# Attention's position scores: two 64-row products side by side in place of one block-diagonal product

## The chip, the cores and the metric

The kernel runs on one core of a Trainium2 chip. The metric is the device time of one execution in microseconds; before the change it is 788.4 us, the median of three runs (787.51 to 788.71). Engines: PE is the matrix engine (TensorE), PEld its weight loads, DVE the vector engine, ACT the scalar engine, POOL GpSimd, SP the queue that issues most DMAs.

## The reference

A small two-layer model on 32 examples of 68 tokens (36 image patches, 32 text tokens) of 256 features: embedding, an attention with relative positions, a quantised feed-forward with a depthwise convolution, a second attention without softmax, and a layer of eight experts of which each token uses one. The change is in the first attention, with 8 heads of 32 features:

```python
q = xh @ Wq + bq
k = xh @ Wk + bk
v = xh @ Wv + bv
p = pe @ Wp                                                    # same for every example
content = jnp.einsum('bqhd,bkhd->bhqk', q + u_bias, k)
pos_score = jnp.einsum('bqhd,khd->bhqk', q + v_bias, p)        # the product that is changed
pos_score = _rel_shift(pos_score)
score = (content + pos_score) / jnp.sqrt(jnp.float32(e))
attn = jax.nn.softmax(score, axis=-1)
ctx = jnp.einsum('bhqk,bkhd->bqhd', attn, v).reshape(b, s, e)
```

The shift pads each row of position scores with a zero in front and reads the padded block again with another row length.

## The kernel before, in words

Features lie on partitions, in two chunks c of 128 (four heads each); tokens lie on the free axis. All of it is float32. A product of 4-byte numbers leaves two records on PE and two weight loads on PEld in the trace.

The first attention goes over 32 batches (one example each) in a software pipeline written out by hand. The function `batches` (L382) runs steps s and calls, in a fixed order per engine, each part for batch s minus its own distance. On PE the order of a step is: content scores of batch s-4 (L1522), the step's "first" projections (L1577, L1573), transposes of the probabilities of s-5 (L1545), values of s-5 turned to tokens (L1530), position scores of s (L1554), transposed context of s-6 (L1538), context product of s-5 (L1562), the "second" projections. Projections of queries and keys work on groups of four batches, so the steps have a pattern of four: one makes the masked keys, which DVE spreads with four instructions per chunk (L1096), one or two make queries (ACT, L766 and L767) or the output projection (DVE, L1091).

Around the position scores: PE writes them into PSUM banks 2 and 3 and counts `at_posps`. ACT copies both banks in one instruction to `posp` (L757) and counts `at_posp`, for which PE's next position product waits. SP sends `posp` to DRAM with rows of 69 numbers (L454) and reads it back shifted with rows of 68 into `poss` (L447). Four steps later DVE adds `poss` to the content scores in banks 4 and 5 (L1075), takes the maximum of each row (L1080), POOL subtracts it (L568), ACT takes the exponent (L735), PE transposes it, ACT copies that (L751) and the values (L740), and PE forms the context (L1562). ACT's order in a step is: exponent, queries, L751, L740, L757, transposed context (L745).

The position weights `pbd` are block-diagonal: for each chunk, 128 rows (four heads of 32 features) by 276 columns (four heads of 69), zero outside a head's own block. One product of 128 rows per chunk thus gives the scores of four heads, chunk c into bank 2 + c. `GN` is the 272 tokens of a group, `SP1` is 69, `HC` is 4.

Of the kernel before, what the change touches and what calls it, by code (L numbers as in the profile page):

```python
# [31 lines left out]
ALU = mybir.AluOpType  # L32
# [6 lines left out]
S = S_IMG + S_TXT  # L39
NTOK = B * S  # L40
D = 256
C = D // P
# [10 lines left out]
TAB = S_TXT + 2  # L53
H, DH = 8, 32
HC = H // C
DEEP = 4
SCORE_LAG = 4
LAG = 6
SHIFTS = 3
SP1 = S + 1  # L60
FF = 1024
FJ = FF // P
GB = 4
# [27 lines left out]
def wait(e, sem, v):  # L91

    if isinstance(v, int) and v <= 0:
        return
    e.wait_ge(sem, v)


def program(nc, a, out):

    ctx = ExitStack()  # L100
    with ctx:
        def sb(name, shape, dt=F32):
            return ctx.enter_context(nc.sbuf_tensor(name, shape, dt))
# [33 lines left out]
        def last_experts():  # L137
            return Region(moe_w, (E - 2) * WE, E * WE)
# [13 lines left out]
        bo0 = sb("bo0", [P, C])  # L152
        hmask = sb("hmask", [P, HC])
        bproj = sb("bproj", [P, C])
# [13 lines left out]
        r = last_experts()  # L168
        patches = r.take([EG, KP, EGN])
        r = Region(tm_t, 0, TILES * D)  # L170
# [5 lines left out]
        r = Region(yT_t, 0, C * NTOK)  # L176
# [4 lines left out]
        r = Region(moe_w, RAW_SLOT * WE, (RAW_SLOT + 1) * WE)  # L181
# [22 lines left out]
        r = Region(tm_t, 0, TILES * D)  # L204
        kbd = [r.take([C, GB, HC * S]) for _ in range(2)]
        r = Region(moe_w, HEAD_SLOT * WE, (HEAD_SLOT + 1) * WE)
        qu = [r.take([C, GN]) for _ in range(3)]
        qv = [r.take([C, GN]) for _ in range(2)]
        ctxT = [r.take([C, GN]) for _ in range(2)]
        r = last_experts()  # L210
        ctxn = r.take([H, DH], parts=S)
        wvo = r.take([C, D])
        bo_v = r.take([C])
        pbd = r.take([C, HC * SP1])
        posp = [r.take([C, HC * SP1], parts=S) for _ in range(SHIFTS)]
        poss = [r.take([C, HC * S], parts=S) for _ in range(SHIFTS)]
        sx = [r.take([H, S], parts=S) for _ in range(2)]
# [5 lines left out]
        r = Region(moe_w, DIAG_SLOT * WE, (DIAG_SLOT + 1) * WE)  # L223
        pe_bd = r.take([C, HC * SP1])
        wp_bd = r.take([P])


        r = last_experts()
# [12 lines left out]
        r = Region(tm_t, TILES * D - JP * 2 * GB * (S + 2), TILES * D)  # L241
        uu = [r.take([2, GB, S + 2]) for _ in range(JP)]
        r = Region(tm_t, 0, TILES * D // 2)
        av = [r.take([2, GN]) for _ in range(2)]

        r = Region(moe_w, DIAG_SLOT * WE, (DIAG_SLOT + 1) * WE)
# [15 lines left out]
        r = Region(tm_t, 0, TILES * D)  # L262
# [13 lines left out]
        r = Region(yT_t, 0, C * NTOK)  # L276
# [25 lines left out]
        r = Region(yT_t, 0, C * NTOK)  # L302
# [9 lines left out]
        ps = ctx.enter_context(nc.psum_tensor("ps", [P, 8, PSUM_W], F32))  # L312
# [69 lines left out]
        def batches(part, order):  # L382

            for s in range(-1, B + LAG + DEEP):
                for name, lag in order:
# [5 lines left out]
        def first_of(s):  # L391

            if s < 0:
                return [("q", 0, 0), ("q", 0, 1)]
            g, r = s // GB, s % GB
            if r == 0:
                return [("k", g, 0)] if g < GROUPS else []
            if r == 1:
                return [("q", g + 1, 0)] if g + 1 < GROUPS else []
            return [("out", g - 2, 1)] if r == 2 and g - 2 in range(GROUPS) else []  # L400

        def second_of(s):
            if s < 0:
                return []
            g, r = s // GB, s % GB
            if r == 0:
                return [("k", g, 1)] if g < GROUPS else []
            if r == 1:
                return [("out", g - 2, 0)] if g - 2 in range(GROUPS) else []
            return [("q", g + 1, 1)] if r == 2 and g + 1 < GROUPS else []  # L410

        turns = {}
        for s in range(-1, B + LAG + DEEP):
            for use in (*first_of(s), *((("ctxT", s - LAG),) if 0 <= s - LAG < B else ()), *second_of(s)):
# [486 lines left out]
        def _(dve):  # L901

            n = [0]
# [31 lines left out]
            for c in range(C):  # L935
                ins = dve.tensor_scalar(posb[:, c], posb[:, c], bproj[:, c:c + 1], None, ALU.add)
# [134 lines left out]
            def add_scores(b):  # L1071
                dve.wait_ge(at_cps, b + 1)
                dve.wait_ge(at_in[b % SHIFTS], 16 * (b // SHIFTS) + 16)
                wait(dve, at_p, b - 1)
                dve.tensor_tensor(sx[b % 2].rearrange("p (a h) c -> p a (h c)", a=C), ps[0:S, 4:6, 0:HC * S],  # L1075
                                  poss[b % SHIFTS], ALU.add).then_inc(at_s, 1)

            def row_max(b):
                dve.wait_ge(at_s, b + 1)
# [2 lines left out]
            def evac_ko(uses):  # L1082

                for use in uses:
# [8 lines left out]
                    else:  # L1093
# [7 lines left out]

            dve.wait_ge(consts, 10)
            batches({"norm": norm_ctx, "add": add_scores, "max": row_max, "ternary": ternary_part,
                     "first": lambda s: evac_ko(first_of(s)), "second": lambda s: evac_ko(second_of(s))},
                    [("norm", LAG), ("add", SCORE_LAG), ("first", 0), ("max", SCORE_LAG), ("ternary", 0), ("second", 0)])
# [339 lines left out]
        def _(pe):  # L1445
            pe.wait_ge(ld_emb, 64)
            for g in range(EG):
                pe.wait_ge(ld_patch[g], 16)
                for c in range(C):
                    m = g * C + c  # L1450
                    wait(pe, emb_out, m - 3)
                    for k in range(KP):
                        ins = pe.matmul(ps[:, m % 4, 0:EGN], wproj[:, k, c * P:(c + 1) * P],  # L1453
                                        patches[:, g, k], start=(k == 0), stop=(k == KP - 1))
                    ins.then_inc(emb_mm, 1)
            pe.wait_ge(txt_step, 11)
            for m in range(4):
                c, half = m // 2, m % 2
# [47 lines left out]
            for k in range(C):  # L1506
                pe.matmul(ps[:, 4 + k, 0:D], wv_bd[:, :], wo[:, k * D:(k + 1) * D],
                          start=True, stop=True).then_inc(at_wvops, 1)
            for c in range(C):
                for k in range(C):  # L1510
                    ins = pe.matmul(ps[:, 6, c:c + 1], wo[:, k * D + c * P:k * D + (c + 1) * P], bv0[:, 0:1],
                                    start=(k == 0), stop=(k == C - 1))
# [36 lines left out]
            def position(b):  # L1549
                g = b // GB  # L1550
                wait(pe, at_free, turns["q", g, 1] + 1)
                wait(pe, at_posp, b)
                for c in range(C):
                    ins = pe.matmul(ps[0:S, 2 + c, 0:HC * SP1], qv[g % 2][:, c, b % GB * S:(b % GB + 1) * S],  # L1554
                                    pbd[:, c], start=True, stop=True)
                ins.then_inc(at_posps, 1)

            def context(b):
# [7 lines left out]
            def project(uses):  # L1566

                for use in uses:
# [6 lines left out]
                    else:  # L1575
# [7 lines left out]
            pe.wait_ge(at_wvo, C)  # L1583
            pe.wait_ge(at_ones, 2)
            batches({"content": content, "v": values, "ctxT": transpose_ctx, "pT": transpose_p, "pos": position,
                     "context": context, "first": lambda s: project(first_of(s)),
                     "second": lambda s: project(second_of(s))},
# [215 lines left out]
            for t in range(TILES - 1):  # L1803
                m = TILES - 1 - t
                ins = pe.matmul(ps[:, 6, (t + 1) * E:TILES * E].rearrange("p (t e) -> p t e", e=E), onesb,
                                ohb[:, t:t + 1, :].to_broadcast([P, m, E]), start=False, stop=(m == 1))
# [165 lines left out]
```

## Time and profile before

| what | value |
|---|---|
| median of the runs | 788.4 us (787.51 to 788.71) |
| the profiled execution | 792.11 us, span 790.2 us, mean granted clock 0.879 |
| PE busy | 633.8 us, 80% of the span |
| DVE, ACT, POOL busy | 401.1, 268.8, 146.2 us |
| first attention, as seen on PE | about 64 to 255 us of the span |
| position product L1554 on PE | 128 records, 39.7 us busy |

Busy time is the union of an engine's records; matmul records overlap, since the next one starts before the end of the one before is written, so the pace of a group is read from start to start, not from the durations. The granted clock is TensorE's share of 2.4 GHz: 1.00 is 2.4, 0.5 is 1.2 GHz. The idle time before an operation stands in square brackets, with the instruction that ended it.

### The profile page before, as it was taken

The numbers are of one execution on the slowest core, as the hardware profiler recorded it, in microseconds if no ns is written. First come the engines' busy times: TensorE is split into PE (matmuls) and PEld (weight loads), VectorE is DVE, ScalarE is ACT, GpSimd is POOL, SyncE is SP. The second block draws the span as 40 slices with busy tenths as digits, with TensorE's granted clock in tenths as the row PEclk, the third lists the DMA queues.
The fourth block names the chain that finished last, engine by engine and source line by source line (L and its number), as shares of the span: only waits on it lengthen the run. The fifth ranks groups of instructions, "written<-read, shape, count | busy, mean of one in ns | idle before, by whom it ended". The sixth has DMA issues, their size and how long they took to land.

```text
span 790.2 us, 11604 instructions
## 1 busy us (share of the span) xinstructions
PE 633.8 (80%) x3552; PEld 459.4 (58%) x3553; DVE 401.1 (51%) x913; ACT 268.8 (34%) x589; POOL 146.2 (18%) x178
## 2 busy tenths in 40 slices
PE   4975788989897638899895499968049999999994
PEld 3752466666666326677674356658026767676763
DVE  5375566555564696988877722272202232323233
ACT  0054354554544227545442231133002222222220
POOL 1020231211224531111111500020620000000065
PEclk9986799999999659999998577765559999999998
DMA  9810333222232700000000670000210010101034
GB/s 344 288 71 8 56 60 60 57 56 56 55 58 60 300 0 1 1 0 1 1 2 0 264 322 0 0 0 1 73 60 27 28 40 27 40 27 40 27 114 160
DMA packets 51865, 54.99 MB, mean 70 GB/s; under 512 B 39516, under 2 KB 47358, under 8 KB 49632
## 3 DMA queue, kind: packets, MB, share of 16 engines
q1 hardware_dynamic: 49544, 48.44, 19.7%
q0 software_dynamic: 1920, 5.51, 2.2%
q10 hardware_dynamic: 360, 0.52, 0.2%
q8 instruction: 23, 0.38, 0.2%
q14 instruction: 18, 0.15, 0.1%
HBM read 35.76 MB, written 18.70 MB: 69 GB/s over the span
## 4 chain that ended last, share of the span: by engine, by line
PE 63%; DVE 17%; issue 9%; ACT 4%; POOL 3%; DMA 3%; DVEq 1%; SPq 0%; ACTq 0%; POOLq 0%
PE ps L1825 11%; PE ps L1846 11%; PE ps L1562 4%; DVE tm L1096 3%; PE ps L1453 3%; PE ps L1616 3%; PE ps L1554 3%; PE ps L1836 3%; PE ps L1573 2%; PE ps L1522 2%; POOL sorted_rows L644 2%; PE ps L1577 2%; PE ps L1700 2%; PE ps L1782 2%; PE ps L1545 2%
## 5 line engine op out<-in xcount | busy, mean ns | idle before, releaser
L1825 PE MATMUL ps<-moe_w,yT 128*128 x192 | 89.0, 607 | 0.6 <-ACT yT L869 0.6
L1846 PE MATMUL ps<-moe_w,yT 128*128 x384 | 86.9, 379 | 1.4 <-ACT yT L880 1.4
L1846 PEld LDWEIGHTS ps<-moe_w,yT 128*128 128x128 f32 x384 | 72.9, 190 | 21.3 <-issue 12.6
L1616 PE MATMUL ps<-tm,moe_w 128*128 128x272 f32 x288 | 71.2, 392 | 0.5 <-DVE tm L1155 0.5
L568 POOL TENSOR_TENSOR moe_w<-moe_w 68x544 f32<-68x544 f32 x32 | 38.6, 1207 | 136.3 <-DVE moe_w L1080 136.3
L1616 PEld LDWEIGHTS ps<-tm,moe_w 128*128 128x128 f32 x288 | 53.1, 189 | 11.1 <-DVE tm L1155 0.7
L1390 DVE COPY yT<-ps 128x512 f32<-128x512 f32 x24 | 16.6, 691 | 80.9 <-PE ps L1825 80.9
L1825 PEld LDWEIGHTS ps<-moe_w,yT 128*128 128x128 f32 x192 | 35.5, 195 | 37.0 <-issue 36.9
L657 POOL DMA_INDIRECT hT<-sorted_out,posu x17 | 16.2, 951 | 179.9 <-DMA sorted_out<-yT 175.0
L1404 DVE TENSOR_TENSOR yT<-ps,wi 128x256 f32<-128x256 f32 x24 | 10.2, 424 | 71.9 <-PE ps L1846 71.9
L869 ACT ACTIVATE yT<-ps 128x256 f32<-128x256 f32 x24 | 9.2, 385 | 102.8 <-PE ps L1814 102.8
L1562 PE MATMUL ps<-moe_w 68*68 68x33 f32 x512 | 37.8, 230 | 3.7 <-ACT moe_w L740 3.4
L1554 PE MATMUL ps<-moe_w 128*68 128x276 f32 x128 | 39.7, 437 | 0.8 <-ACT moe_w L757 0.8
L1096 DVE TENSOR_SCALAR tm<-ps,bk,hmask 128x272 f32<-128x272 f32 x64 | 31.4, 551 | 15.1 <-PE ps L1577 15.1
L1562 PEld LDWEIGHTS ps<-moe_w 68*68 68x68 f32 x512 | 35.9, 147 | 5.3 <-ACT moe_w L751 4.0
L792 ACT ACTIVATE moe_w<-ps,convb 128x272 f32<-128x272 f32 x48 | 23.4, 487 | 39.5 <-PE ps L1616 39.4
L1522 PE MATMUL ps<-tm,moe_w 128*68 128x272 f32 x128 | 35.9, 404 | 0.0
L751 ACT ACTIVATE moe_w<-ps 68x544 f32<-68x544 f32 x32 | 19.8, 620 | 44.3 <-PE ps L1545 44.3
L1453 PE MATMUL ps<-moe_w,tm 128*128 128x288 f32 x96 | 25.4, 430 | 11.5 <-DMA bproj<-in_b_proj 11.5
L874 ACT ACTIVATE yT<-ps 128x512 f32<-128x512 f32 x24 | 14.3, 597 | 59.1 <-PE ps L1825 59.1
L1396 DVE TENSOR_SCALAR yT<-ps,yT 128x128 f32<-128x128 f32 x96 | 27.0, 344 | 12.1 <-PE ps L1836 12.1
L880 ACT ACTIVATE yT<-ps,yT 128x128 f32<-128x128 f32 x96 | 27.4, 368 | 15.6 <-PE ps L1836 15.6
(222 smaller groups left out, 1214.6 us busy)
## 6 DMA issues: line engine op xcount, KB each, us to landing
moe_w<-in_moe_w SPq DMA_DIRECT2D x8, 2048.0 KB, 14.7
shift<-moe_w SPq DMA_DIRECT2D x32, 146.6 KB
moe_w<-shift SPq DMA_DIRECT2D x32, 144.5 KB
moe_w<-in_patches SPq DMA_DIRECT2D x4, 864.0 KB, 12.0
sorted_rows<-moe_w SPq DMA_DIRECT2D x3, 1024.0 KB, 9.9
sorted_out<-moe_w SPq DMA_DIRECT2D x3, 1024.0 KB, 11.4
yT<-sorted_rows SPq DMA_DIRECT2D x24, 128.0 KB, 2.1
sorted_out<-yT SPq DMA_DIRECT2D x24, 128.0 KB, 1.7
```

Of the source, the lines that this page charges most:

```text
L568: gp.tensor_tensor(sx[b % 2], sx[b % 2], mx[b % 2].unsqueeze(2).to_broadcast([S, H, S]), ALU.subtract).then_inc(at_sub, 1)
L880: ins = act.activation(hTm[:, j], ps[:, 2, j * P:(j + 1) * P], ACT.Relu, bias=b1s[par][:, j:j + 1])
L1096: ins = dve.tensor_scalar(kbd[g % 2][:, c].rearrange("p b (h n) -> p b h n", h=HC)[:, :, h], ps[:, 0, 0:GN].rearrange("p (b n) -> p b n", ...
L1396: ins = dve.tensor_scalar(hTm[:, j], ps[:, 3, (j - FJ // 2) * P:(j - FJ // 2 + 1) * P], b1s[par][:, j:j + 1], 0.0, ALU.add, ALU.max)
L1453: ins = pe.matmul(ps[:, m % 4, 0:EGN], wproj[:, k, c * P:(c + 1) * P], patches[:, g, k], start=(k == 0), stop=(k == KP - 1))
L1522: ins = pe.matmul(ps[0:S, 4 + c, 0:HC * S], qu[g % 3][:, c, b % GB * S:(b % GB + 1) * S], kbd[g % 2][:, c, b % GB], start=True, stop=True)
L1554: ins = pe.matmul(ps[0:S, 2 + c, 0:HC * SP1], qv[g % 2][:, c, b % GB * S:(b % GB + 1) * S], pbd[:, c], start=True, stop=True)
L1562: ins = pe.matmul(ps[0:S, 1, h * (DH + 1):(h + 1) * (DH + 1)], prT[:, h], vaug[b % 2][:, h], start=True, stop=True)
L1616: ins = pe.matmul(ps[:, CONV_BANKS[n % 2], 0:GN], diag[:, PE_CHUNKS.index(j), k], uu[j // 2][:, j % 2, :, k:k + S], start=(k == 0), stop=( ...
L1825: ins = pe.matmul(ps[:, half, :], xT[par][:, c * P:(c + 1) * P], moe_w[:, bass.ds(e * WE + c * FF + half * PSUM_W, PSUM_W)], start=(c == 0 ...
L1836: ins = pe.transpose(ps[:, 2 + j // 4, j % 4 * P:(j % 4 + 1) * P], h1[:, j * P:(j + 1) * P], ident[:, :])
L1846: ins = pe.matmul(ps[:, 4 + par, 0:D], hTm[:, j], moe_w[:, bass.ds(e * WE + C * FF + j * D, D)], start=(j == 0), stop=(j == FJ - 1))
```

## The change

Each chunk's product of 128 rows is split in two products of 64 rows, r = 0 and 1, with two heads each: the weights are the same 68 query columns, on the lower or the upper 64 partitions, and the moving data are the 138 columns of `pbd` that belong to those two heads. Lower halves go to bank 2, upper halves to bank 3, chunk c in the c-th half of the bank. Per batch there are four products of 138 columns instead of two of 276. The scores of the heads thus stand in the order (r, c, head) instead of (c, head), through ACT's copy and the transfers, whose shapes stay; DVE's addition reads both PSUM and `poss` with one dimension more, to write the usual order.

```diff
@@ -53,6 +53,7 @@
 TAB = S_TXT + 2
 H, DH = 8, 32
 HC = H // C
+HR = HC // 2
 DEEP = 4
 SCORE_LAG = 4
 LAG = 6
@@ -1072,8 +1073,9 @@
                 dve.wait_ge(at_cps, b + 1)
                 dve.wait_ge(at_in[b % SHIFTS], 16 * (b // SHIFTS) + 16)
                 wait(dve, at_p, b - 1)
-                dve.tensor_tensor(sx[b % 2].rearrange("p (a h) c -> p a (h c)", a=C), ps[0:S, 4:6, 0:HC * S],
-                                  poss[b % SHIFTS], ALU.add).then_inc(at_s, 1)
+                dve.tensor_tensor(sx[b % 2].rearrange("p (a r h) c -> p a r (h c)", a=C, r=2),
+                                  ps[0:S, 4:6, 0:HC * S].rearrange("p a (r n) -> p a r n", r=2),
+                                  poss[b % SHIFTS].rearrange("p r (a n) -> p a r n", a=C), ALU.add).then_inc(at_s, 1)
 
             def row_max(b):
                 dve.wait_ge(at_s, b + 1)
@@ -1551,8 +1553,11 @@
                 wait(pe, at_free, turns["q", g, 1] + 1)
                 wait(pe, at_posp, b)
                 for c in range(C):
-                    ins = pe.matmul(ps[0:S, 2 + c, 0:HC * SP1], qv[g % 2][:, c, b % GB * S:(b % GB + 1) * S],
-                                    pbd[:, c], start=True, stop=True)
+                    for r in range(2):
+                        half = slice(r * HR * DH, (r + 1) * HR * DH)
+                        ins = pe.matmul(ps[0:S, 2 + r, c * HR * SP1:(c + 1) * HR * SP1],
+                                        qv[g % 2][half, c, b % GB * S:(b % GB + 1) * S],
+                                        pbd[half, c, r * HR * SP1:(r + 1) * HR * SP1], start=True, stop=True)
                 ins.then_inc(at_posps, 1)
 
             def context(b):
```

On PE in step 6 (position of batch 6 among the transposes of batch 1's probabilities, its values, batch 0's context and batch 1's context product), and the next step's first projection, before:

```order
L1545 MATMUL ps<-ident,moe_w 68x68 x8
L1530 MATMUL ps<-ident,yT 68x128 x2
L1554 MATMUL ps<-moe_w 68x276 x2
L1538 MATMUL ps<-ident,moe_w 128x68 x2
L1562 MATMUL ps<-moe_w 68x33 x8
L1577 MATMUL ps<-yT,wq_bd 128x272
```

The position scores stand between the values and the transposed context. The same place with the change (lines are a few numbers on):

```order
L1547 MATMUL ps<-ident,moe_w 68x68 x8
L1532 MATMUL ps<-ident,yT 68x128 x2
L1558 MATMUL ps<-moe_w 68x138 x4
L1540 MATMUL ps<-ident,moe_w 128x68 x2
L1567 MATMUL ps<-moe_w 68x33 x8
L1582 MATMUL ps<-yT,wq_bd 128x272
```

L1558 is the position product now, four instructions of 138 columns at the place of two of 276. On PE at the start of the attention (`wk_bd` and `wq_bd` are the projections of keys and queries, the position products of batches 0 to 3 stand among them), before:

```order
L1577 MATMUL ps<-yT,wk_bd 128x272
L1554 MATMUL ps<-moe_w 68x276 x2
L1577 MATMUL ps<-yT,wk_bd 128x272
L1577 MATMUL ps<-yT,wq_bd 128x272
L1554 MATMUL ps<-moe_w 68x276 x4
L1577 MATMUL ps<-yT,wq_bd 128x272
L1554 MATMUL ps<-moe_w 68x276 x2
```

Here PE has little else than position scores between the projections. With the change:

```order
L1582 MATMUL ps<-yT,wk_bd 128x272
L1558 MATMUL ps<-moe_w 68x138 x4
L1582 MATMUL ps<-yT,wk_bd 128x272
L1582 MATMUL ps<-yT,wq_bd 128x272
L1558 MATMUL ps<-moe_w 68x138 x8
L1582 MATMUL ps<-yT,wq_bd 128x272
L1558 MATMUL ps<-moe_w 68x138 x4
```

Nothing changes place; two instructions of 276 columns become four of 138. The other engines have the same instructions in the same order.

## Rows read from the trace of the kernel before

**Rows 1.** The page: busy time of each engine, its share of the span, instructions.
```profile
PE 633.8 (80%) x3552; PEld 459.4 (58%) x3553; DVE 401.1 (51%) x913; ACT 268.8 (34%) x589; POOL 146.2 (18%) x178
```

**Rows 2.** Chain of waits, 104 to 252 us, shares by line.
```profile
by line: PE ps L1562 18.4%; DVE tm L1096 12.9%; PE ps L1554 12.0%; issue 11.0%; PE ps L1522 10.2%; PE ps L1573 9.1%; PE ps L1545 7.2%; PE ps L1577 6.6%; PE ps L1530 3.0%; PE ps L1538 2.9%; ACT moe_w L735 2.2%; ACT moe_w L767 1.9%; POOL moe_
```

**Rows 3.** Timeline of PE, 150 to 170 us: start, duration, operation [idle before, releaser].
```profile
154.97 0.32 PE L1538 MATMUL ps<-ident,moe_w 68*128 68x68 f32 x2 [0.69 <-DVE tm L1096]
...
160.10 1.09 PE L1554 MATMUL ps<-moe_w 128*68 128x276 f32 x4
...
161.39 1.14 PE L1562 MATMUL ps<-moe_w 68*68 68x33 f32 x16
...
165.90 1.09 PE L1554 MATMUL ps<-moe_w 128*68 128x276 f32 x4
...
166.95 1.12 PE L1562 MATMUL ps<-moe_w 68*68 68x33 f32 x16
```

**Rows 4.** Timeline of ACT, the same stretch.
```profile
160.86 0.38 ACT L740 ACTIVATE moe_w<-ps 68x256 f32<-68x256 f32 x1
...
166.40 0.37 ACT L740 ACTIVATE moe_w<-ps 68x256 f32<-68x256 f32 x1
167.03 0.63 ACT L757 ACTIVATE moe_w<-ps 68x552 f32<-68x552 f32 x1 [0.26 <-PE ps L1554]
```

**Rows 5.** Chain of waits, 150 to 172 us, in order: start, length, what.
```profile
166.06 0.93 PE ps L1554 x4
...
167.11 0.96 PE ps L1562 x16
```

**Rows 6.** Timeline of PE, 462.9 to 466.8 us, in the second attention.
```profile
463.55 0.70 PE L1722 MATMUL ps<-tm 16*68 16x68 f32 x8
464.19 1.09 PE L1700 MATMUL ps<-tm,wqkv 128*16 128x272 f32 x4
465.11 0.64 PE L1731 MATMUL ps<-tm 68*16 68x68 f32 x8
465.59 1.08 PE L1707 MATMUL ps<-tm,wqkv 128*16 128x272 f32 x4
466.60 0.36 PE L1713 MATMUL ps<-wqkv,tm 128*68 128x16 f32 x3
```

**Rows 7.** Single lines: durations in ns, least, median, most.
```profile
L1075 DVE TENSOR_TENSOR moe_w<-ps,moe_w x32: 709/720/722, 86.2 to 250.1; 68x544 f32<-68x544 f32 x32
...
L1155 DVE TENSOR_TENSOR tm<-ps,yT x32: 706/718/725, 301.5 to 408.6; 128x544 f32<-128x544 f32 x32
```

**Rows 8.** Windows: length, busy of each engine (instructions), granted clock, DMA share, GB/s.
```profile
66.00:84.00 18.00, 13.11 (x27) 6.29 (x28) 11.04 (x14) 4.50 (x10) 0.79 (x2) 0.53 0.10 20
84.00:94.00 10.00, 5.38 (x29) 3.32 (x28) 7.74 (x14) 2.62 (x5) 2.08 (x2) 0.99 0.34 61
94.00:101.00 7.00, 7.00 (x36) 5.10 (x35) 3.19 (x6) 2.82 (x7) 2.01 (x2) 0.52 0.32 62
...
150.00:200.00 50.00, 44.34 (x379) 33.52 (x378) 28.92 (x60) 24.72 (x55) 10.12 (x10) 1.00 0.30 57
```

**Rows 9.** Chain of waits at the start of attention, 62 to 102 us.
```profile
67.73 1.29 PE ps L1577 x2
...
76.51 1.85 PE ps L1554 x4
...
92.51 0.73 PE ps L1577 x2
93.24 0.48 PE ps L1545 x8
...
99.33 0.91 PE ps L1545 x8
```

**Rows 10.** Timeline of all engines, 64 to 101 us: two position groups on PE.
```profile
93.77 1.93 PE L1554 MATMUL ps<-moe_w 128*68 128x276 f32 x4
...
100.46 0.75 PE L1554 MATMUL ps<-moe_w 128*68 128x276 f32 x2
```

## The prediction

> **What bounds the kernel now.** I read first the page's line of busy times, then the chain of waits of the attention stage, then that stage as a timeline on PE and on ACT, and last the windows with the granted clock. Of a span of 790.2 us PE is busy 633.8 [rows 1]. In the full-clock part of attention, 104 to 252 us, the chain runs mostly on PE; the position product (L1554) holds 12.0% of it, 0.12 x 148 = 17.8 us [rows 2]. That is the number that tempts: halve the product and some 9 us seem to go. The timeline says otherwise.
>
> In the steady part each batch runs on PE: transposed probabilities (L1545), values (L1530), position (L1554), transposed context (L1538), context product (L1562). The context product needs two evacuations by ACT, which run one after the other: the probabilities (L751), then the values (L740). So position is what PE does while ACT evacuates. The question is how long PE has to do something there anyway. Take three steps [rows 3, 4]:
> - Step at 160.10: position starts, its four records hold PE for 0.93 us [rows 5], until 161.03. ACT ends the values at 160.86 + 0.38 = 161.24, and the context product starts at 161.39. ACT is last, by 0.21 us: PE waits already.
> - Step at 165.90: position is over 0.93 later, at 166.83; the values at 166.40 + 0.37 = 166.77; the context product starts at 166.95, 0.18 after the values. In the step before, where ACT was last, that distance was 0.15. So PE is last here by about 0.03 us.
> - Step at 153: L1538 waits 0.69 us for DVE's masked keys (L1096), long after position. DVE is last.
>
> These patterns repeat every four batches, as one step of the first kind, one of the third and two of the second. Position shares a step with a context product in 27 steps (32 batches, five steps of distance), so PE is last in some 14 of them, by 0.03 us.
>
> **The change part by part.** *The products.* Before, 2 products of 276 columns over 128 rows per batch, each two records in the trace: 4 records, 0.93 us, so 0.2325 per record [rows 5]. After, 4 products of 138 columns over 64 rows, 8 records of half that, 0.116 us. The columns add up to the same, so if nothing runs side by side the product still takes 8 x 0.116 = 0.93 us: the upper bound. The lower bound is the pace at which small records follow each other with new weights of 68 columns: the context product's 16 records take 0.96 us, 0.060 each [rows 5], so 8 x 0.06 = 0.48. Between them: the two records of one product use the same 64 rows and must follow one another, and the queue is in order. The first record of the upper half can run beside the second of the lower half, and so on: five slots for eight records, 5 x 0.116 = 0.58 us. I take 0.58, because it is the only value that keeps both the order and the overlap; the ends stay for the range.
>
> *The switches.* Position now stands as a 64-row form between 128-row forms (L1530 before it, L1538 behind it). The kernel has such changes of form later, in the second attention, where 16-row products stand between 128-row ones. Eight records of L1722 (16 rows) start at 463.55; eight of L1731 take 0.48 by the starts (465.11 to 465.59), so the next group, L1700 with 128 rows, was due at 464.03 and starts at 464.19: 0.16 us. Four records of L1707 start at 465.59; four of L1700 take 0.92 (464.19 to 465.11), so L1713 was due at 466.51 and starts at 466.60: 0.09 us [rows 6]. I take the middle, 0.12 per switch, two per batch, 0.24; from 0 to 0.16 each is open. The Trainium skill, TensorEngine Tiling (Array Packing), section Key Properties, says that changing the tiling mode drains the engine; it speaks against this change, and the two gaps agree with it. By that rule the product costs 0.58 + 0.24; without it 0.58, and the sum below would be the same, since ACT ends the step either way; only the second rival rests on it.
>
> So position takes 0.58 + 0.24 = 0.82 us where it took 0.93. What does PE win? It reaches the context product 0.11 us sooner, but in the 14 steps only 0.03 until ACT is last: 14 x 0.03 = 0.4 us; nothing in the others. The rest of the shortening turns into PE waiting for L740. ACT itself cannot move: it waits 0.26 us for position (L757 at 167.03) [rows 4], but only after the evacuations that matter here.
>
> *DVE's addition and the transfers.* The addition (L1075) keeps its 544 elements per partition, read as 2 x 2 x 136 instead of 2 x 272. It takes 0.720 us now; a DVE operation elsewhere with 544 elements in pieces of 68, L1155, takes 0.718 [rows 7]. I take 0; up to 0.02 more in each of 32 batches would still lie beside PE's work in most steps. ACT's copy, the round trip through DRAM and all waits keep their shapes. The heads stand in another order in between, no size changes.
>
> *The start at the lower clock.* From 66 to 84 us the granted clock is 0.53 on average with PE busy 13.11 of 18 us; from 84 to 94 it is 0.99; from 94 to 101 it is 0.52, after PE had been busy 5.38 of 10; then, PE having been busy 7.00 of 7, it is 1.00 (the levels are 1.2 and 2.4 GHz) [rows 8]. The work of PE there is largely position products, as the order at the start of attention shows. At the lower clock a position product takes 1.85 us [rows 9]; after, five slots at half the clock and two switches, 5 x 0.2325 + 2 x 0.2 = 1.56 (the switch at that clock is an estimate, from 0.12 at the full one). On the chain that happens twice (at 76.51 and 93.93): 2 x 0.3 = 0.6 us won. Against it: position was much of what kept PE busy before the rise at 84, and now there is less of it. If the rise comes only at the next busy stretch, then the two products of q at 92.51 (0.73) take as long as those of k at 67.73 (1.29), and the eight transposes at 93.24 (0.48) as long as at 99.33 (0.91) [rows 9]: 0.56 + 0.43 = 1.0 us lost. For the same reason I count one step of the steady part at the lower clock: from position to position it took 100.46 - 93.77 = 6.69 us at the start, the same kind of step takes 165.90 - 160.10 = 5.80 later [rows 3, 10]: 0.9 us.
>
> **Sum.** -0.4 - 0.6 + 1.0 + 0.9 = +0.9 us, within rounding of each term. The profiled execution took 792.11 us (790.2 span and 1.9 around it), 3.7 over the median of 788.4; the change is the same in both, so 788.4 + 0.9 = 789.3, call it 789.2. A difference of under 0.2%, 1.6 us, cannot be told from none here.
>
> **Rivals.**
> - *The clock falls in the steady part.* There PE is busy 44.34 of 50 us, at 1.00 throughout [rows 8]. Position is 27 x 0.93 = 25 us of PE's work in the stage, and now 0.11 us per batch more is spent waiting, and 0.24 on switches. For it: the clock fell twice in this same stage when PE had less to do. Against: 44 of 50 is well over the 5.38 of 10 after which it fell. Price: three to six steps at the lower clock at 0.9, in place of one: +1.8 to +4.5 on the sum; about 792.
> - *No overlap, but the switches (slower, one mechanism).* The two row groups run one after the other, position takes 0.93 + 0.24 = 1.17. It decides as soon as position exceeds ACT's cover of 0.90 us, in the 14 steps where PE is last: 14 x 0.24 = 3.4 us; in the ACT-bound steps the 0.21 us of slack takes most of it. With the 1.0 us of the start: 788.4 + 3.4 + 1.0 = 792.8, and up to 796 if the clock falls too. For it: no row of this case shows two products side by side. Against: the halves share neither rows nor a bank.
> - *Faster: the shortening is followed through.* If ACT, freed 0.11 us earlier by L757, passes that on to its next evacuations, and does so in all 27 steps, 27 x 0.11 = 3.0 us go, less the 0.9 us of the clock: 786.3. For it: 12.0% of the chain. Against: in the chain L757 does not stand between position and the next step; L740 is already behind.
> - *The overlap is perfect (0.48) and the clock holds.* Then -0.4 - 0.6: 787.4, no change still.
>
> **How the numbers follow.** Forecast with the clock about as before, the fourth rival with it: 0.43. Clock falls in the steady part: 0.22, of which a quarter stays within 1.6 us. No overlap: 0.19. Faster: 0.16. So faster 0.16; same 0.43 + 0.05 = 0.48 less 0.03 for a forecast that slips over the bound; slower the rest, 0.39. The range reaches from the edge of the faster case, 786.6, to 795.0, which leaves out the worst of the second rival. The likeliest case alone: 787.4 to 790.2.
>
> **What would show it.** In the changed trace: the position group of a batch from its first start to L1538's start, 0.82 us if right, near 0.48 or 1.17 if a bound holds; gaps near 0.1 us on both sides of it; starts of the upper half's records during the lower half's; PE waiting for ACT's L740 before the context product in every step but those that wait for DVE, 0.1 us or more each; the step times of four batches unchanged (5.80 among them); DVE's addition at 0.72. The clock row shows whether 84 to 94 and the steady part hold 1.00. I am wrong if a full-clock step from position to position gets shorter by more than 0.05 us, or if the stage is longer while the clock is 1.00 throughout and position takes under 0.9.

## The result: slower by 0.6%, and the profile after

| | before | after |
|---|---|---|
| median of 20 runs each, us | 791.06 | 797.1 |
| ratio of the runs compared | | 1.0061 [1.0042, 1.008] |
| profiled execution, us (span) | 792.11 (790.2) | 797.93 (795.9) |
| mean granted clock of that execution | 0.879 | 0.871 |

The ratio leaves out executions more than 1.5% above the fastest of their kernel: five of the 20 after (801.8 to 811.1 us, granted clock 0.846 to 0.861) and two of the 20 before (799.9 and 801.7). The kernel before also measured 0.3% more in this series than the 788.4 us it had been given; on that footing the change comes to 788.4 x 1.0061 = 793.2. Either way it is slower, by the ratio 4.8 us (3.3 to 6.3) of 791; the medians are 6.0 apart.

The page of the changed kernel, busy times and the granted clock in 40 slices [rows 1]:

```profile
PE 636.6 (80%) x3680; PEld 460.2 (58%) x3681; DVE 401.4 (50%) x913; ACT 268.0 (34%) x589; POOL 146.1 (18%) x178
...
PEclk9976899998999669999998577765559999999998
```

128 records more (4 per batch) and no visible difference in any engine's sum. What the change does must be read in the stage.

Chain of waits of the same stretch, 104 to 252 us, shares by line [rows 2]; position is now L1558, the context product L1567, the masked keys L1098:

```profile
by line: PE ps L1567 19.6%; issue 12.9%; DVE tm L1098 12.8%; PE ps L1524 11.3%; PE ps L1578 9.1%; PE ps L1582 8.2%; PE ps L1558 5.9%; PE ps L1547 5.3%; PE ps L1540 3.8%; PE ps L1532 2.2%; ACT moe_w L768 2.0%; ACT moe_w L736 1.8%; ACT moe_w 
```

Position fell from 12.0% to 5.9%: 9 us left the chain by this view. But "issue" rose from 11.0 to 12.9, and so did the context product (18.4 to 19.6), the content scores (10.2 to 11.3), the projections of L1582 (6.6 to 8.2) and the transposed context (2.9 to 3.8); the transposed probabilities and the values fell. The timelines of PE and of ACT show where the time went [rows 3, 4]:

```profile
159.98 0.69 PE L1558 MATMUL ps<-moe_w 64*68 64x138 f32 x8
160.60 0.34 PE L1540 MATMUL ps<-ident,moe_w 68*128 68x68 f32 x2
161.18 1.14 PE L1567 MATMUL ps<-moe_w 68*68 68x33 f32 x16 [0.24 <-ACT moe_w L741]
...
165.46 0.38 PE L1532 MATMUL ps<-ident,yT 128*68 128x128 f32 x2
165.78 0.69 PE L1558 MATMUL ps<-moe_w 64*68 64x138 f32 x8
166.40 0.34 PE L1540 MATMUL ps<-ident,moe_w 68*128 68x68 f32 x2
166.70 1.14 PE L1567 MATMUL ps<-moe_w 68*68 68x33 f32 x16
...
170.69 0.69 PE L1558 MATMUL ps<-moe_w 64*68 64x138 f32 x8
```

```profile
160.65 0.38 ACT L741 ACTIVATE moe_w<-ps 68x256 f32<-68x256 f32 x1
160.91 0.64 ACT L758 ACTIVATE moe_w<-ps 68x552 f32<-68x552 f32 x1
...
166.18 0.37 ACT L741 ACTIVATE moe_w<-ps 68x256 f32<-68x256 f32 x1
166.51 0.63 ACT L758 ACTIVATE moe_w<-ps 68x552 f32<-68x552 f32 x1
```

Both context products start 0.15 us after ACT ends the values (160.65 + 0.38 + 0.15 = 161.18; 166.18 + 0.37 + 0.15 = 166.70): ACT is last in both, where before it was PE in the second. The step is 165.78 - 159.98 = 5.80 us, as before; the next 4.91, where it was 4.93. The four-batch pattern, from position to position, is 21.74 us (138.24 to 159.98) against 21.78 (138.32 to 160.10).

Four windows of 0.12 us over one position group, of its instructions alone (columns: length, busy of PE and PEld with instructions, granted clock, DMA share, GB/s), show the row groups at work:

```profile
165.76:165.88 0.12, 0.10 (x2) 0.10 (x4) 1.00 0.32 66
165.92:166.04 0.12, 0.12 (x4) 0.12 (x4) 1.00 0.33 68
166.04:166.16 0.12, 0.12 (x6) 0.12 (x4) 1.00 0.33 61
166.16:166.28 0.12, 0.12 (x6) 0.05 (x2) 1.00 0.36 64
```

Records start in pairs, 7 ns apart (165.776 and .783, .948 and .955, 166.065 and .072, 166.183 and .190): four slots, not five, the first 0.172 us long and the others 0.117. Each later window touches records of more than one pair, which is why it counts four and six. The upper and the lower half run side by side throughout.

DVE's addition, in ns least, median, most [rows 7]:

```profile
L1076 DVE TENSOR_TENSOR moe_w<-ps,moe_w x32: 705/720/722, 87.9 to 251.3; 68x544 f32<-68x544 f32 x32
```

So far everything stands as before, but for 0.01 us per batch won. The windows by the granted clock do not [rows 8] (columns as there):

```profile
66.00:84.00 18.00, 10.60 (x40) 5.36 (x42) 11.04 (x14) 5.53 (x13) 0.79 (x2) 0.58 0.07 14
84.00:94.00 10.00, 5.09 (x28) 2.77 (x24) 6.14 (x11) 2.44 (x5) 1.99 (x1) 0.91 0.33 62
94.00:101.00 7.00, 6.34 (x71) 4.94 (x72) 5.33 (x9) 4.47 (x10) 2.63 (x2) 1.00 0.34 59
101.00:150.00 49.00, 43.01 (x388) 31.54 (x387) 28.79 (x58) 23.98 (x54) 11.88 (x10) 0.97 0.34 61
150.00:200.00 50.00, 44.54 (x394) 32.53 (x393) 28.63 (x60) 23.57 (x54) 8.98 (x9) 0.93 0.31 57
200.00:254.00 54.00, 47.02 (x460) 36.30 (x460) 30.59 (x64) 25.07 (x58) 13.16 (x13) 1.00 0.26 49
```

The steady part, at 1.00 before, is at 0.97 and 0.93 between 101 and 200 us. One of its three falls, on PE's timeline:

```profile
193.02 0.69 PE L1558 MATMUL ps<-moe_w 64*68 64x138 f32 x8
...
194.92 1.93 PE L1524 MATMUL ps<-tm,moe_w 128*68 128x272 f32 x4
196.64 1.11 PE L1582 MATMUL ps<-yT,wk_bd 128*128 128x272 f32 x2
197.55 1.09 PE L1547 MATMUL ps<-ident,moe_w 68*68 68x68 f32 x8
...
198.79 0.69 PE L1558 MATMUL ps<-moe_w 64*68 64x138 f32 x8
```

The content scores (L1524) take 1.93 us where they take 1.08 to 1.11 elsewhere, the transposes (L1547) 1.09 for 0.64: the level of 1.2 GHz (the granted clock is 0.50 from 195.1 to 198.5 us). From position to position this step is 5.77 us; of its kind at full clock, 4.10 (148.96 to 153.06). The next step, which then waits less for DVE, gives 0.58 back (198.79 to 205.13 is 6.34; 153.06 to 159.98, 6.92). So this fall cost 1.67 - 0.58 = 1.1 us. The one at 106 to 110 cost about the same (5.78 and 6.40 for 4.10 and 6.92), the one at 178 us 0.6 (174.79 to 182.30 is 7.51 for 6.92): 2.8 us in this execution.

Yet the attention of this execution is not longer than before. From its first query product to its last projection, start to start, it takes 197.48 us; before it took 198.90. The start explains that: the position product of batch 6 begins 32.64 us after the first query product here and 36.19 before (99.41 and 100.46 us of the span), so the start won 3.5 us in this execution, and the three falls took 2.8 of them back. The 5.7 us by which this span is longer lie outside the changed stage: 2.5 ahead of it (the first query product starts at 66.77, before at 64.27) and 4.6 behind it. Of these, 3.4 are in the feed-forward between the attentions, which takes 109.35 us here from the first to the last product of its first projection (L1609) and 105.97 in the profile of before, at a clock of 0.84 between 335 and 355 us. All profiles of the kernels below but that of e7_fill_steady have it at 105.96 to 105.99. One execution is thus no measure of the change; the clock over many is. The median of the granted clock of the runs compared is 0.866 after; it is 0.881 to 0.883 for the kernel before, in the three series with the experiments below.

### The profile page after: what moved, and what is told of

Same layout as the page of the kernel before. It is cut to its first block, busy times and chain, and to the rows that moved or that the text cites. A ratio compares the mean times of both kernels' runs of the same rounds, so it can differ in the third digit from the quotient of the medians.

```text
span 795.9 us, 11860 instructions
## 1 busy us (share of the span) xinstructions
PE 636.6 (80%) x3680; PEld 460.2 (58%) x3681; DVE 401.4 (50%) x913; ACT 268.0 (34%) x589; POOL 146.1 (18%) x178
## 3 DMA queue, kind: packets, MB, share of 16 engines
q1 hardware_dynamic: 49544, 48.44, 19.6%
## 4 chain that ended last, share of the span: by engine, by line
PE 61%; DVE 17%; issue 9%; ACT 5%; POOL 3%; DMA 3%; DVEq 1%; SPq 0%; ACTq 0%; POOLq 0%
PE ps L1830 11%; PE ps L1851 10%; PE ps L1567 4%; PE ps L1621 4%; PE ps L1455 3%; DVE tm L1098 3%; PE ps L1841 3%; PE ps L1582 2%; PE ps L1578 2%; PE ps L1524 2%; POOL sorted_rows L645 2%; PE ps L1705 2%; PE ps L1787 2%; DVE moe_w L1202 1%; DVE bn L988 1%
## 5 line engine op out<-in xcount | busy, mean ns | idle before, releaser
L1621 PE MATMUL ps<-tm,moe_w 128*128 128x272 f32 x288 | 74.6, 406 | 0.5 <-DVE tm L1157 0.5
L1621 PEld LDWEIGHTS ps<-tm,moe_w 128*128 128x128 f32 x288 | 55.2, 197 | 12.3 <-DVE tm L1157 0.7
L1406 DVE TENSOR_TENSOR yT<-ps,wi 128x256 f32<-128x256 f32 x24 | 10.2, 425 | 71.9 <-PE ps L1851 71.9
L1567 PE MATMUL ps<-moe_w 68*68 68x33 f32 x512 | 37.2, 228 | 5.2 <-ACT moe_w L741 5.2
L1098 DVE TENSOR_SCALAR tm<-ps,bk,hmask 128x272 f32<-128x272 f32 x64 | 31.4, 551 | 15.8 <-PE ps L1582 15.8
L1567 PEld LDWEIGHTS ps<-moe_w 68*68 68x68 f32 x512 | 34.7, 144 | 7.5 <-ACT moe_w L752 6.5
L1524 PE MATMUL ps<-tm,moe_w 128*68 128x272 f32 x128 | 38.2, 424 | 0.0
L1157 DVE TENSOR_TENSOR tm<-ps,yT 128x544 f32<-128x544 f32 x32 | 22.9, 718 | 18.1 <-PE ps L1609 18.1
```

Source lines behind the costliest of these rows:

```text
L1098: ins = dve.tensor_scalar(kbd[g % 2][:, c].rearrange("p b (h n) -> p b h n", h=HC)[:, :, h], ps[:, 0, 0:GN].rearrange("p (b n) -> p b n", ...
L1524: ins = pe.matmul(ps[0:S, 4 + c, 0:HC * S], qu[g % 3][:, c, b % GB * S:(b % GB + 1) * S], kbd[g % 2][:, c, b % GB], start=True, stop=True)
L1567: ins = pe.matmul(ps[0:S, 1, h * (DH + 1):(h + 1) * (DH + 1)], prT[:, h], vaug[b % 2][:, h], start=True, stop=True)
L1621: ins = pe.matmul(ps[:, CONV_BANKS[n % 2], 0:GN], diag[:, PE_CHUNKS.index(j), k], uu[j // 2][:, j % 2, :, k:k + S], start=(k == 0), stop=( ...
```

## The experiments

The question: is the loss made by the row groups themselves (their switches, their layout), or by TensorE's clock, which falls because position now holds it for less time? Ratios are to the kernel before on the same chip.

| run | median us | ratio | median granted clock | us at 1.2 GHz in the profile: 66 to 101, 101 to 254 |
|---|---|---|---|---|
| before (three series) | 790.3, 790.1, 791.8 | 1 | 0.883, 0.883, 0.881 | 23.8, 0 |
| after | 797.1 | 1.0061 [1.0042, 1.008] | 0.866 | 16.9, 9.9 |
| e1_again | 796.9 | 1.005 [1.0007, 1.0094] | 0.865 | 29.8, 13.8 |
| e2_full_rows | 790.6 | 0.998 [0.9951, 1.0009] | 0.883 | 13.1, 1.1 |
| e3_half_columns | 797.0 | 1.0082 [1.0054, 1.011] | 0.865 | 22.4, 18.1 |
| e4_filler | 796.0 | 1.0058 [1.0024, 1.0092] | 0.869 | 17.1, 9.2 |
| e5_fill_all | 792.0 | 1.0012 [0.9987, 1.0036] | 0.887 | 6.6, 2.9 |
| e6_before_fill_start | 790.9 | 1.0005 [0.9981, 1.0029] | 0.887 | 3.2, 3.2 |
| e7_fill_steady | 789.6 | 1.000 [0.9968, 1.0032] | 0.881 | |
| e8_before_fill_all | 790.3 | 0.9992 [0.9965, 1.002] | 0.890 | 0, 2.2 |
| e9_fill_steady_2 | 790.5 | 1.000 [0.9971, 1.0028] | 0.878 | 17.1, 2.9 |
| e10_fill_start | 791.5 | 0.9996 [0.9961, 1.0031] | 0.885 | 3.2, 9.2 |

The last column is worked out from the windows of rows 8 and those of the other traces: length x (1 - clock) x 2 of each window, summed, since the lower level is half the upper. In e2, e6 and e8 what it has behind 101 us is the fall at the end of the attention, from 250 to 253 us on, which the kernel before has at 254; their steps between are at full clock.

**e1_again**: the changed kernel itself, unedited.

> The changed kernel once more, unchanged. Clock theory (less work on TensorE in the attention lets its clock fall there): ratio to before near 1.006 again, and the granted clock under 1.00 in one or more stretches between 101 and 254 us. Chance theory (the attention is as long as before, and the difference is where the clock happens to fall in stages that are not changed): ratio 1.000 +- 0.003. Either way position takes 0.71 us per batch and full-clock steps 5.80 and 4.9 us.

It repeats the loss and the lower clock. Its windows show that the place of the falls varies between executions: here the clock stays down through the start, and the attention takes 202.49 us, 3.6 more than in the profile of before.

```profile
84.00:94.00 10.00, 7.22 (x29) 3.79 (x28) 5.73 (x12) 2.50 (x5) 2.00 (x1) 0.67 0.33 61
94.00:101.00 7.00, 6.43 (x38) 4.89 (x39) 3.62 (x7) 3.21 (x7) 2.01 (x1) 0.50 0.34 58
101.00:150.00 49.00, 43.66 (x367) 32.33 (x367) 28.42 (x56) 21.76 (x49) 10.56 (x8) 0.89 0.30 56
```

**e2_full_rows**: the changed arrangement (four products of 138 columns, the same banks, order of heads and addition by DVE), but each product over all 128 rows of the block-diagonal weights: no row groups, no switches, no overlap.

```diff
+                    for r in range(2):
+                        ins = pe.matmul(ps[0:S, 2 + r, c * HR * SP1:(c + 1) * HR * SP1],
+                                        qv[g % 2][:, c, b % GB * S:(b % GB + 1) * S],
+                                        pbd[:, c, r * HR * SP1:(r + 1) * HR * SP1], start=True, stop=True)
```

> Four products of 138 columns as in the change, same banks and same addition on VectorE, but each over all 128 rows (the other half of the rows meets zeros): no row groups, no switch of form, no overlap. Position should take 0.93 us again with 8 records. Clock theory: ratio to before 1.000 +- 0.002, clock 1.00 from 101 to 254 us. Theory that the new layout of the addition or the number of instructions costs: 1.004 or more. Chance theory: 1.000 +- 0.003 too.

No loss, and no fall of the clock in the steady part; windows of its trace:

```profile
101.00:150.00 49.00, 42.60 (x394) 35.33 (x393) 27.87 (x57) 25.16 (x56) 10.93 (x10) 1.00 0.34 60
150.00:200.00 50.00, 44.15 (x399) 36.21 (x397) 29.83 (x62) 24.03 (x54) 9.82 (x9) 1.00 0.31 58
```

The number of instructions, the order of heads and DVE's strided read are thereby cleared. The busy times of these 50 us cannot be set against each other (44.15 here, 44.54 in the changed kernel), since at the lower clock each record lasts longer. A fair comparison is one pattern of four steps at full clock, from position to position: before, after, e2, e3 and e4 (which follow), columns as in rows 8:

```profile
144.13:165.90 21.77, 19.29 (x163) 14.45 (x162) 12.53 (x27) 10.79 (x25) 4.37 (x4) 1.00 0.30 56
144.04:165.78 21.74, 18.78 (x178) 14.01 (x177) 12.55 (x27) 10.66 (x25) 4.36 (x4) 1.00 0.34 60
142.61:164.39 21.78, 19.32 (x179) 16.02 (x177) 12.53 (x28) 10.77 (x25) 4.37 (x4) 1.00 0.34 59
126.46:148.18 21.72, 17.86 (x162) 14.24 (x161) 12.53 (x27) 10.42 (x25) 4.37 (x4) 1.00 0.30 56
144.43:166.16 21.73, 20.14 (x184) 15.13 (x183) 12.54 (x27) 10.64 (x25) 4.37 (x4) 1.00 0.33 60
```

In that time PE is busy 19.3 us in the two kernels whose clock holds, and 18.8 and 17.9 in the changed kernel and e3, whose clock falls. But e4, at 20.1, falls too: PE's busy time alone does not foretell the clock.

e2 also serves as a measure of the change of form, since it has none: its 128-row products follow the values, and the transposed context follows them, without a gap. From the values to position it is 0.22 us, where the changed kernel has 0.32 (165.46 to 165.78), and position itself takes 0.94 us, as long as eight records of 0.117.

```profile
164.17 0.39 PE L1532 MATMUL ps<-ident,yT 128*68 128x128 f32 x2
164.39 1.10 PE L1557 MATMUL ps<-moe_w 128*68 128x138 f32 x8
165.33 0.29 PE L1540 MATMUL ps<-ident,moe_w 68*128 68x68 f32 x2
```

**e3_half_columns**: the kernel before, with half of each product's columns left out from the second batch on (half of the heads' position scores are then not computed).

```diff
+                    n = HC * SP1 if b == 0 else HC * SP1 // 2
+                    ins = pe.matmul(ps[0:S, 2 + c, 0:n], qv[g % 2][:, c, b % GB * S:(b % GB + 1) * S],
+                                    pbd[:, c, 0:n], start=True, stop=True)
```

> The kernel before, but from the second batch on only the first 138 of 276 columns of each position product are computed (two of four heads of each chunk are left out, their scores stay those of the first batch). Position takes about 0.47 us of 128-row work, no row groups and no switches: TensorE has as little to do as in the change. Clock theory: slower than before like the change, 1.003 to 1.008, with falls of the clock in the attention. Theory that the switches of form cost: 0.998 to 1.000, because nothing drains.

It shortens position as the change does, to 0.47 us, with nothing of row groups in it. PE's timeline (position, transposed context, context product, next position) and the steady windows:

```profile
148.18 0.63 PE L1555 MATMUL ps<-moe_w 128*68 128x138 f32 x4
148.65 0.29 PE L1538 MATMUL ps<-ident,moe_w 68*128 68x68 f32 x2
149.20 1.14 PE L1563 MATMUL ps<-moe_w 68*68 68x33 f32 x16 [0.26 <-ACT moe_w L740]
...
153.10 0.63 PE L1555 MATMUL ps<-moe_w 128*68 128x138 f32 x4
```

```profile
101.00:150.00 49.00, 42.02 (x352) 33.65 (x350) 28.79 (x56) 22.66 (x52) 11.65 (x9) 0.92 0.31 58
150.00:200.00 50.00, 42.92 (x360) 33.19 (x359) 27.23 (x56) 23.90 (x56) 9.82 (x9) 0.93 0.28 54
```

The step at full clock is 153.10 - 148.18 = 4.92, as with the whole product (4.93) and with row groups (4.91): ACT's cover takes all. And the clock falls, for a loss of 0.8%. A kernel without switches loses about as much (the intervals overlap); less time on position is enough.

**e4_filler**: the changed kernel with products that nobody reads, two ahead of each group's first query projection, one ahead of the transposes of one batch in four.

```diff
+            def filler(n):
+                for k in range(n):
+                    pe.matmul(ps[:, 6 + k, 0:GN], wk_bd[:, :], yT[:, 0, 0:GN], start=True, stop=True)
...
+                if b > 2 and (b + LAG - 1) % GB == 3:
+                    filler(1)
...
+                    if what == "q" and c == 0 and g > 1:
+                        filler(2)
```

> The change plus products that nobody reads, where TensorE waits anyway: two of 272 columns per group while VectorE makes the masked keys (1.1 us wait) and one while ScalarE makes the exponent (0.6 us wait). They give back about three quarters of the columns times rows that the change takes away. Clock theory: ratio to before falls from 1.006 to 0.999 - 1.002, and the clock stays 1.00 from 101 to 254 us. Switch theory and chance theory: as the change, no better than it by more than 0.002.

No recovery: three falls remain (106, 178 and 222 us), and so does the loss. That could refute the clock, or the fill was too little and in the wrong places; the next kernels decide that. The fill did go into waits: of the 1.14 us for DVE ahead of the queries 0.23 is left (159.01 us), and of the 0.58 us for ACT ahead of the transposes 0.13 (148.40 to 148.53). What stays is the wait ahead of the transposed context, here in the step in which the clock falls:

```profile
176.87 0.31 PE L1540 MATMUL ps<-ident,moe_w 68*128 68x68 f32 x2 [1.00 <-DVE tm L1098]
...
178.89 2.02 PE L1524 MATMUL ps<-tm,moe_w 128*68 128x272 f32 x4
```

**e5_fill_all**: the changed kernel, filled at the start (17 products ahead of projections) and in the steady part, now also ahead of the transposed context that waits 1.00 us for DVE.

```diff
+            fills = {("q", 0, 1): 1, ("k", 0, 0): 1, ("k", 0, 1): 1, ("q", 1, 0): 4, ("q", 1, 1): 1, ("k", 1, 1): 5, ("q", 2, 0): 4,
+                     **{("q", g, 0): 2 for g in range(3, GROUPS)}}
...
+                if (b + LAG) % GB == 0 and b + LAG < B:
+                    pe.wait_ge(at_s, b + 3)
+                    filler(2, 4)
...
+                if b > 2 and (b + LAG - 1) % GB == 3:
+                    filler(1)
...
+                    filler(fills.get(use, 0))
```

> The change plus unread products of 272 columns over 128 rows in TensorE's waits, more than in the last one: in the steady part two per group while VectorE makes the keys before the transposed context (1.0 us wait), two before the next queries (1.1 us), one before the transposed probabilities that wait for the exponent (0.6 us); and at the start of the attention 17 in the waits for keys and queries. Clock theory: no falls from 101 to 254 us and fewer before, ratio to before 0.993 to 0.999. If what is lost has nothing to do with the clock: 1.005 or more.

The loss goes (1.0012), but the gain that was expected does not come. In the steady part one fall is left, at 104 us. The start and the steady part:

```profile
66.00:84.00 18.00, 14.92 (x79) 9.37 (x79) 11.05 (x14) 5.51 (x11) 0.79 (x2) 0.91 0.14 28
...
150.00:200.00 50.00, 48.60 (x425) 36.11 (x423) 30.22 (x63) 23.73 (x53) 9.82 (x9) 1.00 0.30 56
```

**e6_before_fill_start**: the kernel before with the 17 products of the start alone (e5's first line of `fills`).

> The kernel before plus the same 17 unread products at the start of the attention only, none in the steady part. Clock theory: the start (64 to 101 us) gets shorter by 2 to 4 us because the clock stays at 1.00 more of the time, ratio 0.995 to 0.998; steady steps as before (5.54, 6.75, 5.08, 4.40 us from content product to content product). If the start is bound by VectorE and the transfers whatever the clock does: 1.000 to 1.003.

**e8_before_fill_all**: the kernel before with all of e5's products.

> The kernel before (two products of 276 columns) with all the fillers of the first kernel of this set. The clock holds in the steady part without them, so the steady fillers should do nothing: as the kernel before with the fillers of the start, 0.995 to 0.998. Against the first kernel of this set it shows what the change is worth when the clock holds in both: expected within 0.2%, since a full-clock group of four steps is 21.75 us with the change and 21.77 without.

Neither got faster, which e8 was to do, and e6 if the clock set the pace of the start. In e6 the start runs mostly at the upper level (0.91 from 66 to 84 us, 1.00 from there to 101), and in these two profiles the first attention is some 3 us shorter (195.36 and 195.60 us for 198.90), but no median shows it. Nor does filling by itself shift the kernel: what e5 wins back, it wins back from the change.

**e7_fill_steady**: the changed kernel with e5's steady products alone.

```diff
-            fills = {("q", 0, 1): 1, ("k", 0, 0): 1, ("k", 0, 1): 1, ("q", 1, 0): 4, ("q", 1, 1): 1, ("k", 1, 1): 5, ("q", 2, 0): 4,
-                     **{("q", g, 0): 2 for g in range(3, GROUPS)}}
+            fills = {("q", g, 0): 2 for g in range(3, GROUPS)}
```

> The change plus the steady fillers of the first kernel of this set alone (five products per group of four batches), none at the start. Clock theory: no falls between about 112 and 254 us, those of the start stay; ratio 1.001 to 1.004, below the change's 1.005 to 1.006 and above the first kernel's. If the loss sits in the steady part alone: 0.999 to 1.001.

Parity. Its profiled execution took 810.56 us, with falls from 92 to 119 us and in stages that the edit does not touch, and is not read here; **e9_fill_steady_2** is the same kernel once more.

> The change plus the steady fillers alone, a second time, since its profiled run before had further falls in stages that are not changed. If what the change loses is lost to falls in the steady part (112 to 254 us): ratio 0.998 to 1.002 and no fall there. If at least half is lost at the start (64 to 112 us): 1.002 to 1.004.

Parity again, with one fall at 106 us and the steady part at 1.00 from 110 us on. Against e4 its fill in the steady part has two products more per group, in the wait ahead of the transposed context; the two intervals still touch (0.9971 to 1.0028, 1.0024 to 1.0092).

```profile
150.00:200.00 50.00, 48.84 (x438) 36.83 (x439) 28.93 (x60) 24.41 (x56) 10.20 (x10) 1.00 0.31 58
```

**e10_fill_start**: the changed kernel with the start's products alone.

```diff
-                     **{("q", g, 0): 2 for g in range(3, GROUPS)}}
+                     }
```

> The change plus the 17 fillers at the start alone. If the loss sits in the steady part: 1.003 to 1.006 with one to three falls between 112 and 254 us, each making one or two steps 0.5 to 1.2 us longer than 5.54, 6.75, 5.07, 4.38. If it sits at the start: 1.000 to 1.002, first content product near 80 us instead of 85.

This was to tell the start's share from the steady part's, and does not: it too comes to parity, though its steady part still falls three times.

```profile
66.00:84.00 18.00, 13.39 (x67) 7.97 (x66) 11.04 (x14) 6.86 (x15) 0.79 (x2) 0.91 0.08 16
...
150.00:200.00 50.00, 43.97 (x404) 32.46 (x403) 28.98 (x61) 23.50 (x54) 9.84 (x9) 0.97 0.31 57
```

With intervals of 0.3% on each side, two halves of a 0.6% loss cannot be separated. In the table's last column the kernels that lose have 26 us or more at the lower level in attention (26.3 to 43.6), those at parity 24 or less (2.2 to 23.8). That is one profile each, and I take it as a sign, not as a measure. The lengths of the first attention in the same profiles separate them less well: 197.48 us after, 202.49 in e1, 203.10 in e3 and 198.42 in e4, against 198.90 before and 195.12 to 197.16 in e2, e5, e6, e8, e9 and e10.

## Why the prediction was wrong, point by point

- *The products, "five slots for eight records, 5 x 0.116 = 0.58".* Wrong in the harmless direction. I held that one product's two records must follow each other and that this costs a slot; they pair up from the first slot on, four slots of 0.172 and three times 0.117, 0.52 in all, between my lower bound and my value. That lower bound came from records of 33 columns and says little of records of 138.
- *The switches, 0.12 each.* Right: counting 0.112 us for the last record of the values and 0.117 for the last pair of position, PE is empty for 0.09 us ahead of position (165.687 to 165.776) and 0.10 behind it (166.300 to 166.398); e2, without the change of form, has neither gap. The rule of the Trainium skill that was weighed there (TensorEngine Tiling (Array Packing), Key Properties: a change of tiling mode drains the engine) agrees with these gaps. Position takes 0.62 + 0.09 = 0.71 us in place of 0.93, where I had 0.82.
- *"Position is what PE does while ACT evacuates", 14 x 0.03 = 0.4 us.* Right, and the part that spared a forecast of 9 us: a full-clock pattern of four batches gains 0.04 us, 7 of them in the stage 0.3. e3 shows the same cover with another edit.
- *DVE's addition, 0.* Right: 0.720 before and after.
- *The clock, "I count one step of the steady part at the lower clock: 0.9 us", with +1.0 for the start and -0.6 for its shorter products.* This is the step that failed. The mechanism was in the text, as the first rival, with "three to six steps at the lower clock at 0.9" and 0.22 for its chance; the trace of the change has three falls at 0.6 to 1.1 us, 2.8 in all, where I had one at 0.9, and the runs together lose 4.8 (3.3 to 6.3) where my sum had 0.9. The term for the start (+1.0 and -0.6) has no one size: up to batch 6 the start was 3.5 us shorter in the profile of after, and 0.2 longer in e1 (36.40 for 36.19). What misled me was the sentence against the rival, "44 of 50 is well over the 5.38 of 10 after which it fell": PE's busy time does not tell when the clock holds, for it also fell among steps that have PE busy 20.14 of 21.73 us (e4). The step of the pattern that waits 1.14 us for DVE already had PE idle longest; the change stretched another wait from 0.69 to 1.00 us and put 0.24 us of waiting for ACT ahead of a context product, so that in a pattern of four steps PE is idle 2.96 us where it was 2.48, and the falls came.
- *The second rival, no overlap.* Refuted: the halves overlap fully. Its price by the switches is refuted too: with the switches in them the full-clock steps are no longer than before (5.80 and 4.91 us), and e3 loses without any.
- *The range.* Its upper end, 795.0, held 788.4 x 1.0061 = 793.2, but not the median measured, 797.1: the kernel before moved up as well, from 788.4 to 791.06, on which three runs gave no warning. I had left no room for that.

Shown, by the medians and the granted clock of many runs: less time on position lowers TensorE's clock and costs 0.5 to 0.8% of the run, with row groups or without (e1, e3 against e2), and unread products in the attention undo it (e5, e7, e9, e10), though not wherever they are put (e4). Open: where in the run the time is lost. The attention is longer in the profiles of e1 and e3 (by 3.6 and 4.2 us) but not in those of after and e4, and no run divides the loss between the start, the steady part and the stages behind the attention, such as the feed-forward with its falls in the profile of after. Open too is why the start's products alone suffice in e10, with three falls left in the steady part.

## What to carry to other kernels

Before shortening a product on TensorE, look at what ends last beside it: where an evacuation covers it, the shortening buys only a wait. If TensorE is the engine that sets most steps and its granted clock stands at the upper level, price the wait itself as well: a few steps at half speed cost more than the product saved. Try the same shortening without the new mechanism (fewer columns), as e3 did; it tells in one run whether the mechanism or the shortening is at fault. Unread products in the waits can bring the clock back (e5, e9, e10; not e4), but brought no version here that beats the kernel before. And compare the granted clock of many runs, not of one profile: the profile of the changed kernel has a shorter attention than that of the kernel before.

## What the runs showed of the hardware that was not expected

- Two products of 64 rows in the two halves, issued in turn in one queue and each of two records, start 7 ns apart; a pair of 138 columns takes 0.117 us (the first of a group 0.172), as long as one record of 138 columns over all 128 rows in e2 (0.94 us for eight).
- The granted clock falls to the lower level among steps that at full clock have PE busy 86% of the time by its records (18.78 of 21.74 us), in e4 even 93% (20.14 of 21.73), with no wait on PE over 1.14 us there.
- Where it falls differs from one execution to the next of the same kernel: in the profile of after at 106, 178 and 195 us, in e1_again from 92 to 112 and at 184.
